# Last phase of a four-layer kernel: the second norm's scaling, the combining of expert rows and the turned rows change places within an iteration

## What was changed

VectorE: the scaling of the second norm's rows moves ahead of the other work of slot 11 but for the head's maximum; the combining of sequence i+2 and the pick of i+3 move from slots 10 and 11 to slots 11 and 12; the first norm's scaled rows from slot 14 to 15. ScalarE: the squares of i+2 move from slot 12 to slot 13. TensorE: in slot 12 the turned rows of i-2 are ahead of the last four products of the down projection of i-3, and no longer behind them.

```diff
 TensorE, between(h)
+                    if h == 12 and i.has(-2):
+                        if i.has(0):
+                            pe.wait_ge(C.m_cut, i.n * 2 + 1)
+                        else:
+                            pe.wait_ge(act_done, (i.n - 2) * HB)
+                        pe.wait_ge(xr4_done, i.n - 1)
+                        turn_rows(x4r, LO_BANK, tr4_made)
                     if h in (9, 10, 11, 12) and i.has(-3):
...
                         values(C, xt[:, i.par], w3at, HI_BANK)
-                    if h == 12 and i.has(-2):
-                        if i.has(0):
-                            pe.wait_ge(C.m_cut, i.n * 2 + 1)
-                        else:
-                            pe.wait_ge(act_done, (i.n - 2) * HB)
-                        pe.wait_ge(xr4_done, i.n - 1)
-                        turn_rows(x4r, LO_BANK, tr4_made)
 ScalarE
-                    if h == 12 and i.has(2):
+                    if h == 13 and i.has(2):
                         squares(x3r[i.at(2).four], ss, x3_done, i.n + 3, sq3_done, i.at(2))
 VectorE
-                    if h in (10, 11) and i.has(2):
-                        combine(i.at(2), h - 10)
-                    if h == 11 and i.has(3):
-                        pick(i.at(3))
-                    if h in (10, 11, 12) and i.has(-1):
-                        for stage in {10: (0,), 11: (1, 2), 12: (3,)}[h]:
-                            normalise(C, i.at(-1), 0, stage)
                     if h == 11 and i.has(-2):
                         r = i.at(-2)
                         dve.wait_ge(rr4_done, r.n + 1)
                         if r.past(1):
                             dve.wait_ge(tr4_made, r.n)
                         scaled(x4, x4r, rr4).then_inc(xr4_done, 1)
+                    if h in (10, 11, 12) and i.has(-1):
+                        for stage in {10: (0,), 11: (1, 2), 12: (3,)}[h]:
+                            normalise(C, i.at(-1), 0, stage)
+                    if h in (11, 12) and i.has(2):
+                        combine(i.at(2), h - 11)
+                    if h == 12 and i.has(3):
+                        pick(i.at(3))
...
-                    if h == 14 and i.has(2):
+                    if h == 15 and i.has(2):
                         rows_normed(i.at(2))
```

## What the kernel has to compute

```python
x = x + _L2(...)    # mixture of experts: every row takes two experts' outputs, weighted
def _tc_rmsnorm(x, t, gw, gb, bw, bb):
    g, b = (t @ gw.T + gb)[:, None, :], (t @ bw.T + bb)[:, None, :]
    return g * x * rsqrt(mean(x * x, -1, keepdims=True) + EPS) + b
x = x + _attention(_tc_rmsnorm(x, t, g1w, ...), Wq, Wk, Wv, Wo)      # 16 heads of 16
x = x + (silu(n2 @ gate_w.T) * (n2 @ hid_w.T)) @ out_w.T             # n2 = _tc_rmsnorm(x, t, g2w, ...)
```

## Baseline

| what | value |
|---|---|
| median of the runs | 1798.46 us |
| profiled execution's own time | 1799.75 us |
| its span | 1797.2 us |
| mean granted clock of TensorE over the span | 0.968 |
| TensorE matmul busy | 1633.5 us (91%) |
| VectorE busy | 835.3 us (46%) |
| ScalarE busy | 800.0 us (45%) |
| GpSimd busy | 505.9 us (28%) |
| chain that ended last, share of TensorE | 72% |

### One profiled run, no edit

How to read it: one execution, slowest core, us unless ns; L and a number is a source line. 1 busy time by engine, 2 the same in 40 slices (tenths; PEclk the granted TensorE clock), 3 DMA queues, 4 the chain that set the end, 5 groups by cost and what they waited for, 6 DMA issues and landing times.

```text
span 1797.2 us, 31034 instructions
## 1 busy us (share of the span) xinstructions
PE 1633.5 (91%) x9842; PEld 1262.5 (70%) x9843; DVE 835.3 (46%) x1935; ACT 800.0 (45%) x1577; POOL 505.9 (28%) x829
## 2 busy tenths in 40 slices
PE   5789889999839999999999997899989999999998
PEld 4456656666528888888888874677767777777766
DVE  5568778887750000000000235556556555665543
ACT  3456656666622222222222225555545555555431
POOL 1235545555540000000000214344424433332000
PEclk7889999999979999999999997999999999999999
DMA  6555545555541222121221344333323333332100
GB/s 163 166 158 145 125 128 126 140 142 127 173 156 59 85 85 85 41 85 41 85 85 41 112 112 122 77 81 85 84 73 86 83 84 85 80 97 63 34 10 14
DMA packets 132651, 171.55 MB, mean 95 GB/s; under 512 B 15360, under 2 KB 108576, under 8 KB 131760
## 3 DMA queue, kind: packets, MB, share of 16 engines
q1 hardware_dynamic: 109728, 118.92, 25.8%
q0 software_dynamic: 12736, 41.43, 6.9%
q10 hardware_dynamic: 10064, 9.70, 1.6%
HBM read 108.37 MB, written 57.43 MB: 92 GB/s over the span
## 4 chain that ended last, share of the span: by engine, by line
PE 72%; DVE 6%; issue 6%; DMA 4%; ACT 3%; SPq 1%; POOL 1%; ACTq 0%; DVEq 0%; POOLq 0%
PE ps L1110 14%; PE ps L1162 11%; PE ps L1123 7%; PE ps L1096 6%; PE ps L1242 6%; PE ps L799 6%; PE ps L921 5%; PE ps L897 4%; PE ps L907 4%; PE ps L936 2%; PE ps L1222 2%; PE ps L956 2%; DMA oT<-oT 1%; DVE mx L1646 1%; ACT Qst L1330 1%
## 5 line engine op out<-in xcount | busy, mean ns | idle before, releaser
L1646 DVE TENSOR_REDUCE mx<-ps 128x2 f32<-128x512 f32 x512 | 350.1, 690 | 170.7 <-PE ps L897 146.1
L1325 ACT ACTIVATE pr<-ps 128x512 f32<-128x512 f32 x512 | 299.7, 598 | 140.0 <-PE ps L907 122.2
L1162 PE MATMUL ps<-xnT,ew 128*128 128x256 f32 x1024 | 248.2, 387 | 23.0 <-issue 14.2
L1110 PE MATMUL ps<-hid,ew 128*128 128x256 f32 x1152 | 255.5, 380 | 2.0 <-ACT hid L1415 1.9
L1835 DVE TENSOR_TENSOR ey<-ps,eb 128x512 f32<-128x512 f32 x36 | 24.9, 692 | 473.0 <-PE ps L1123 473.0
L897 PE MATMUL ps<-Kst,Qst 96*128 96x256 bf16 x1024 | 202.5, 281 | 44.8 <-DVE mx L1646 23.7
L1110 PEld LDWEIGHTS ps<-hid,ew 128*128 128x128 f32 x1152 | 216.0, 190 | 31.9 <-ACT hid L1415 3.9
L1162 PEld LDWEIGHTS ps<-xnT,ew 128*128 128x128 f32 x1024 | 186.1, 191 | 62.0 <-issue 25.0
L907 PE MATMUL ps<-Qst,Kst 120*128 120x256 bf16 x1024 | 199.6, 277 | 17.3 <-ACT pr L1325 15.7
L897 PEld LDWEIGHTS ps<-Kst,Qst 96*128 96x128 bf16 x1024 | 87.7, 99 | 132.5 <-DVE mx L1646 46.4
L1415 ACT ACTIVATE hid<-ps,c 128x256 f32<-128x256 f32 x144 | 59.5, 472 | 205.0 <-PE ps L1096 192.5
(11 more groups left out here) (262 smaller groups left out, 2196.1 us busy)
## 6 DMA issues: line engine op xcount, KB each, us to landing
qk_parts<-parts SPq DMA_DIRECT2D x64, 384.0 KB, 3.0
Kst<-qk_parts SPq DMA_DIRECT2D x64, 192.0 KB
Qst<-qk_parts SPq DMA_DIRECT2D x64, 192.0 KB
ex<-expert_in SPq DMA_DIRECT2D x37, 256.0 KB, 2.7
expert_out<-ey ACTq DMA_DIRECT2D x36, 256.0 KB, 2.2
Kst<-qk_parts SPq DMA_DIRECT2D x64, 128.0 KB
Qst<-qk_parts SPq DMA_DIRECT2D x64, 128.0 KB
ew<-in_W POOLq DMA_DIRECT2D x16, 512.0 KB, 5.9
```

Of the source, the lines that this page charges most:

```text
L1110: last = mm(bank(2 + m, 0), w2[:, k, m * P:m * P + P], hid[:, 0, k, :], start=k == 0, stop=k == MB - 1)
L1162: last = mm(bank(b, u), Wgu[:, k, lo:lo + P], n2T[:, k, :], start=k == 0, stop=k == KB - 1)
L1325: go(pr[:, h % 8, :, :].rearrange("p a s -> p (a s)"), bank(T_BANK + h % 2), ACT.Exp, scale=SCALE).then_inc(a.exp_done, 1)
L1646: v.reduce_max(mx[:, :, h], two(S_BANK + h % 2), axis=AX).then_inc(a.s_max, 1)
```

## Forecast, written ahead of the run

The prediction took TensorE to set the pace where the change acts. Its terms, -13.5 - 6 + 1 = -18.5 us, gave 1780 us, range 1773 to 1790, with chances of 0.83 faster by over 0.5%, 0.13 within and 0.04 slower.

## Timing with the edit

New time over old: 1.0132, so slower.

The changed kernel takes 1820.58 us, the median of 4 runs (1820.06 to 1829.79), against 1798.37 us for the kernel before on the same chip: 1.0132 times as long, with a 95% interval of 1.0113 to 1.0151. It is slower by 1.3%. The profiled execution took 1820.06 us with a span of 1817.3 us, 20.1 us more than before, at a mean granted clock of 0.959.

What follows compares the result with a forecast made beforehand.

Steps and rivals of the forecast that it cites:

- The wait ahead of the gate and up products: TensorE, mostly slot 13: turned rows ahead of four down products hide the modulation; 13.5 of 14.1 us in 16 places go.
- Iteration 2 would gain 6 us with its clock: Iteration 2, turned rows: scaled rows no longer wait behind the combining; 5.5 us sooner, 6 counted with the clock.
- In settled iterations the combining and the loads behind it on the queue have slack; early ones lose about 1 us: Combining, picks, squares, first norm and queued loads come a slot later: no settled loss, about +1 us in early iterations.
- The strongest way to the other side: VectorE's slot 12 overfull, maxima 1.5 us late each iteration, scores wait: about 1804 us; chance of any slower result 0.04.
- The sum, -18.5 us: Whole kernel: -13.5 at gate and up products, -6 in iteration 2, +1 in early iterations, giving 1780 us.

## Afterwards

### Why the prediction was wrong

The main cause of the slowdown is a queue, not an engine. The change does the combining of the experts' rows a slot later. SyncE's load of `x2` waits for the first half of that combining, and the six loads of the next sequence's queries and keys stand behind it in SyncE's program. They start 2.7 us later, and TensorE stands still for 44.8 us in 13 places at the scores that need them, against 5.7 us in two before. With the six loads put ahead of the `x2` load, and nothing else, the changed kernel took 1773.3 us in place of 1820.6, and only the two early stops, 5.2 us, were left.

- *The wait ahead of the gate and up products, 14.1 us in 16 places, would go, 13.5 of it counted.* Right: it fell to 0.8 us, 13.4 us less. The turned rows stand ahead of 1.89 us of down products, which hide the modulation.
- *Iteration 2 would gain 6 us with its clock.* The mechanism was right, the size a little high: the scaled rows no longer stand behind the combining, the wait fell from 6.37 to 1.80 us, and the turn behind it from 1.09 to 0.63 us, 5.0 us together. The scaling was counted at 0.62 us. It began 0.03 us after the reciprocal root and took 1.61 us, with a GpSimd instruction of 1.25 us running beside it. In the changed kernel the scaling takes 1.55 to 1.63 us in the three iterations where the two overlap and 0.60 to 0.61 us in the thirteen others. No run moved that GpSimd instruction alone, so that it is the cause is likely and not shown.
- *In settled iterations the combining and the loads behind it on the queue have slack; early ones lose about 1 us.* This is the step that failed. The term was +1 us, and it measured 39.1 us of added waits: 26.2 us in ten settled iterations, which were counted at nothing, and 12.9 us in the early ones. The queue was named, but its slack was given no number and no row. The rows of the issues look harmless: they begin at 1402.95 and the last is over at 1406.43, ten microseconds ahead of the first scores at 1416.55. They do not hold the transfers. In the changed kernel the scores started 11.4 to 13.5 us after the first of these issues; laid on the 13.6 us that the kernel before has there, that is a slack of 0.1 to 2.2 us, an estimate. With the combining, its picks, squares and first norm back in their old slots and the rest of the change kept, the settled iterations had no stop at 13.05 us, so the slack was 0.55 us or more. The change used 3.8: 2.7 from the later issue, and 1.1 from TensorE, which arrives sooner because of the very gain that was forecast. With the loads of the kernel before made later by one changed wait, that kernel took 1837.0 us against 1801.0, with no engine's work moved.
- *The strongest way to the other side is VectorE's slot 12, with maxima 1.5 us late.* Wrong mechanism: from 1080 us on, the scores' waits for the maxima are 3.2 us after and 4.9 us before. With VectorE's new order kept and only the loads moved the kernel was the fastest of all. The time on that side was also too mild, 1804 us.
- *The sum, -18.5 us.* As the worth of the orders on the engines it stands: with the loads ahead of the `x2` load in both, the changed order took 0.9855 and the old one 0.9961 times the kernel before, 19 us apart, uncertain by some 5. As a forecast of the kernel it does not, since one term missed by 38 us.

Two things made the loss larger than the late start. GpSimd's gathers of the experts' rows run at the same time as the loads: with the gathers alone moved some 6 us later, the changed kernel took 1804.0 us and the waits 33.7 us. And after five of the ten settled stops TensorE's next gate and up block took 3.00 to 3.62 us in place of 1.89, a lower level of its clock: over 1240 to 1280 us the granted clock was 0.91 in place of 1.00, which in levels is a part at 1.2 GHz and the rest at 2.4.

The Trainium skill, "Perfetto Trace Analysis", section "Per-instruction lifecycle: what the profiler-reported window actually captures", says that for a DMA instruction the whole data movement falls outside the profiled window. The trace agrees: the last `Qst` issue ended at 1428.40, and the scores that wait for it began at 1436.41. The Trainium skill, "DMA: Bandwidth & Descriptors", section "Issuing engines are not separate DMA queues", says that transfers started by different engines share the same 16 DMA engines and interleave. The 11.1 us of waits that went when the gathers, which GpSimd starts, were moved away from SyncE's loads agree with it.

### What to carry to other kernels

A unit of work that is moved later holds back whatever waits for it, and on an issuing queue also all that merely stands behind that wait in program order. For each such transfer, compare the time from issue to the first use with the slack that is left, and take the landing from the consumer that waits for it or from a DMA's landing time, never from the length of the issue row. Ask also which other transfers it will meet at its new time. A gain on the pacing engine makes it arrive sooner everywhere, so it takes from the slack of every transfer by its own amount; add it to the delay before saying that there is room.

### What the runs showed of the hardware

- Six loads of 768 KB in all were awaited until 11.4 to 13.5 us after the first issue when they met an output store and four gathers, though their six issue rows take only 3.3 us. With the gathers moved away the same span was 11.0 to 12.3 us. In the kernel before with its loads held back, where the first gather came 3.1 to 3.9 us after the first issue and not 5.1 to 6.1, it was 12.7 to 15.1 us.
- A stop can cost more than its own length. In the changed kernel the settled stops of 3.32, 3.58, 3.67 and 3.90 us and one of 1.87 us were followed by a gate and up block of 3.00 to 3.62 us; those of 1.56, 1.70, 2.31 and 2.46 us and another of 1.87 us by one of 1.89 us. So the length of a stop alone did not decide it.
- VectorE's scaling, two instructions of 128x256, took 1.55 to 1.63 us in the three iterations of the changed kernel where a GpSimd instruction of 128x512 ran beside it, and 0.60 to 0.61 us in the thirteen others. The kernel before, where the two meet in two iterations, has 1.55 and 1.62 us there and 0.61 to 0.62 us elsewhere.
